# A retention layer in a decoder kernel: the steps behind the sums are placed in other slots

**Profiler page.** One profiled execution on the slowest core, in us unless ns is written; L12 is line 12 of the kernel. 1 busy time (PEld: TensorE's weight loads), 2 busy tenths in 40 slices (PEclk: granted clock), 3 DMA queues, 4 the chain that ended last, 5 costly groups with the idle time before them and its releaser, 6 DMA issues.

```text
span 1302.8 us, 45849 instructions
## 1 busy us (share of the span) xinstructions
PE 1043.9 (80%) x17645; PEld 742.8 (57%) x17645; DVE 909.0 (70%) x2367; ACT 815.2 (63%) x1864; POOL 926.1 (71%) x881
## 2 busy tenths in 40 slices
PE   5888888789889888898887888775889899998340
PEld 2555555555555554554544554555888899997000
DVE  4677777666777887767777777964556566664884
ACT  2455555588989886676776767533555566665455
POOL 4788888776666657667776667785677766666797
PEclk9999999897999998778888998867899999999555
DMA  5465332122222222122221221211223333332353
GB/s 158 130 189 151 83 87 67 54 64 62 72 79 79 81 62 69 50 80 76 67 70 42 71 72 55 70 38 37 58 71 78 80 99 99 99 96 78 120 146 96
DMA packets 132181, 108.61 MB, mean 83 GB/s; under 512 B 19563, under 2 KB 122476, under 8 KB 131932
## 3 DMA queue, kind: packets, MB, share of 16 engines
q1 hardware_dynamic: 123548, 88.29, 24.8%
q0 software_dynamic: 8416, 17.38, 4.2%
HBM read 41.58 MB, written 26.75 MB: 52 GB/s over the span
## 4 chain that ended last, share of the span: by engine, by line
PE 38%; ACT 16%; issue 15%; DVE 12%; POOL 12%; DMA 5%; SPq 1%; DVEq 1%; ACTq 0%; POOLq 0%
ACT Kz L686 7%; PE bank L1204 6%; PE bank L1213 6%; PE bank L546 4%; PE bank L442 3%; DMA xrow<-block_rows 3%; PE bank L549 3%; PE bank L611 3%; POOL Plo L766 2%; DVE P L838 2%; ACT P L725 2%; DVE st L870 2%; POOL block_rows L784 2%; POOL mrs L1385 2%; PE bank L449 2%
## 5 line engine op out<-in xcount | busy, mean ns | idle before, releaser
L766 POOL TENSOR_TENSOR Plo<-P 128x1024 f16<-128x1024 f32 x192 | 364.1, 1898 | 183.0 <-ACT P L725 152.3
L1256 POOL DMA_INDIRECT expert_rows<-yo,ix x135 | 169.3, 1254 | 87.2 <-DVE ix L1250 54.5
L1227 ACT ACTIVATE G<-bank,we 128x128 f32<-128x128 f32 x540 | 154.1, 368 | 84.6 <-PE bank L1204 84.6
L814 DVE TENSOR_REDUCE mx<-bank 128x16 f16<-128x1024 f32 x128 | 156.8, 1225 | 37.6 <-PE bank L464 36.9
L686 ACT ACTIVATE Kz<-kh,col 128x512 f16<-128x512 f16 x256 | 163.2, 715 | 0.1
L784 POOL DMA_INDIRECT block_rows<-xs,slots x128 | 136.9, 1069 | 36.3 <-issue 35.4
L1204 PE MATMUL bank<-hTb,we 128*128 128x128 f32 x1080 | 147.3, 281 | 9.4 <-ACT hTb L1220 9.4
L1213 PE MATMUL bank<-we,G 128*128 128x128 f32 x1080 | 147.2, 280 | 0.4 <-ACT G L1227 0.4
L509 PEld LDWEIGHTS bank<-Vh,P 64*128 64x128 bf16 x3072 | 121.7, 94 | 41.7 <-issue 27.9
L725 ACT ACTIVATE P<-bank 128x1024 f32<-128x1024 f32 x128 | 131.1, 1024 | 21.2 <-PE bank L486 20.9
L1238 DVE COPY we<-wx 128x1156 f32 x135 | 105.3, 780 | 54.7 <-issue 44.5
(11 more groups left out here) (187 smaller groups left out, 2194.0 us busy)
## 6 DMA issues: line engine op xcount, KB each, us to landing
Qz<-qh SPq DMA_DIRECT2D x192, 64.0 KB
Kst<-kh SPq DMA_DIRECT2D x192, 64.0 KB, 2.0
xrow<-block_rows SPq DMA_DIRECT2D x135, 65.0 KB
y_t<-expert_rows SPq DMA_DIRECT2D x16, 512.0 KB, 4.2
Qz<-ql SPq DMA_DIRECT2D x96, 64.0 KB
Kst<-kl SPq DMA_DIRECT2D x96, 64.0 KB, 2.0
xT<-xt SPq DMA_DIRECT2D x16, 256.0 KB, 2.9
xs<-x SPq DMA_DIRECT2D x16, 256.0 KB, 3.5
```

The costliest lines, as they stand in the source:

```text
L766: pool.tensor_tensor(Plo[n % 3][:, :], P32[n % 3][:, :], upper(n), ALU.subtract).then_inc(f_Pl.of(n), 1)
L814: dve.tensor_reduce(columns, bank[:, S_BANK:S_BANK + 2, :].rearrange("p r (j i k) -> p r j i k", i=2, k=S), AX_X, ALU.max, negate=True).th ...
L1227: i = act.activation(G[b][:, c, :], bank[:, 2 + p, c * P:(c + 1) * P], ACT.Gelu_apprx_tanh, bias=we[b][:, B1 + c:B1 + c + 1])
L1256: pool.indirect_dma_start(ydst[:, :], bass.IndirectOffsetOnAxis(ix2[s % 4][:, :], 0), yo[s % 4][:, :], None).then_inc(b_sc.of(s), 16)
```

**Old kernel.**

| | us |
|---|---|
| median of 3 runs | 1306.31 |
| lowest and highest run | 1303.31, 1313.96 |
| the profiled execution, time | 1304.11 |
| its span in the profile | 1302.8 |

**Task.**

```python
Q = (x @ Wq + bq).reshape(B, S, H, DH).transpose(0, 2, 1, 3)
K = (x @ Wk + bk).reshape(B, S, H, DH).transpose(0, 2, 1, 3)
V = (x @ Wv + bv).reshape(B, S, H, DH).transpose(0, 2, 1, 3)
scores = jnp.einsum('bhsd,bhtd->bhst', Q, K) / math.sqrt(DH)
retained = jnp.einsum('bhst,bhtd->bhsd', scores * mask, V)     # mask: 0.99 ** (i - j) below the diagonal
retained = retained.transpose(0, 2, 1, 3).reshape(B, S, D)
normed = (retained - mu) * jax.lax.rsqrt(var + LN_EPS) * gamma + beta
G = jax.nn.sigmoid(x @ Wg + bg)
...
x = _layernorm(x + (normed * G @ Wo + bo), axis=-1)
```

**Patch.** For the groups in the retention stage, the values projection V(g) stands at slot 0 of the next group instead of slot 3 of its own; its sum with the bias (V32) and the high part (Vh) are made in slot 1 and the low part (Vl) in slot 2, where all three were in slot 0. The turn moves from slot 1 to 2, its copy, the gate multiplication and the output projection from 2 to 3, the residual from slot 3 to slot 0 of the next group. The first norm has its statistics on VectorE in slot 0 (before: slot 3 ahead of it), its scale factors on GpSimd in slot 0 behind `Plo` (before: ahead of it), its normalisation on ScalarE in slot 1 (before: 0). The second norm's normalisation is in slot 3, before in slot 0 of the group behind, and both normalisations stand behind the gate in ScalarE's order. Where the group of the slot is not a retention group, the turn and the output projection stay where they were, but the first normalisation of a retention group is in slot 1 there too. The arithmetic is the same.

```diff
--- before.py
+++ after.py
@@ -367,6 +367,9 @@
     def begun(g):
         return 0 <= g < GROUPS
 
+    def retains(g):
+        return begun(g) and kind(g) == "ret"
+
     def last(g):
         return begun(g) and kind(g) == "self"
 
@@ -591,7 +594,7 @@
             for t in range(GT):
                 i = pe.matmul(bankB[0:32, t * P:(t + 1) * P], mx[m % 2][:, t, :], ident16[:, :], start=True, stop=True)
             i.then_inc(f_mT.of(m), 1)
-        if k == 1 and begun(g - 4):
+        if k == (2 if retains(g) else 1) and begun(g - 4):
             if begun(g - 1):
                 pe.wait_ge(*(f_V32 if kind(g - 1) == "ret" else f_Vl)(g - 1))
             else:
@@ -603,7 +606,7 @@
             else:
                 pe.wait_ge(*f_O(2 * (g - 4) + 1))
             pe_turn(bankB, O[g % 2]).then_inc(f_OT.of(g - 4), 1)
-        if k == 2 and begun(g - 4):
+        if k == (3 if retains(g) else 2) and begun(g - 4):
             pe.wait_ge(*f_OTs(g - 4))
             if kind(g - 4) == "ret":
                 pe.wait_ge(*f_OTg(g - 4))
@@ -611,17 +614,25 @@
                 i = pe.matmul(bankB[:, t * P:(t + 1) * P], OT[g % 2][:, t * P:(t + 1) * P], weights_of(g - 4)["O"],
                               start=True, stop=True)
             i.then_inc(f_out.of(g - 4), 1)
-        if k == 3 and begun(g):
-            if begun(g - 1):
-                pe.wait_ge(*f_Vl(g - 1))
+        if k == 0 and retains(g - 1):
+            if begun(g - 5):
+                pe.wait_ge(*f_r(g - 5))
+            elif begun(g - 2):
+                pe.wait_ge(*f_V32(g - 2))
+            pe_values(g - 1)
+        if k == 3 and begun(g) and not retains(g):
+            pe.wait_ge(*f_Vl(g - 1))
             if begun(g - 2) and kind(g - 2) != "ret":
                 pe.wait_ge(*f_mTs(softmaxed(g - 2)))
             if begun(g - 4):
                 pe.wait_ge(*f_r(g - 4))
-            for t in range(GT):
-                i = pe.matmul(bankB[:, t * P:(t + 1) * P], source_of(g)[:, t * P:(t + 1) * P], weights_of(g)["V"],
-                              start=True, stop=True)
-            i.then_inc(f_V.of(g), 1)
+            pe_values(g)
+
+    def pe_values(g):
+        for t in range(GT):
+            i = pe.matmul(bankB[:, t * P:(t + 1) * P], source_of(g)[:, t * P:(t + 1) * P], weights_of(g)["V"],
+                          start=True, stop=True)
+        i.then_inc(f_V.of(g), 1)
 
     def first_later(s):
 
@@ -733,11 +744,11 @@
 
     def act_slot(s):
         g, k = s // GT, s % GT
-        if k == 0 and begun(g - 1):
+        if k == 0 and begun(g - 1) and not retains(g - 1):
             act_values(g - 1)
         if k == 1 and begun(g - 2) and kind(g - 2) != "ret":
             act_maxima(g - 2)
-        if k == 2 and begun(g - 4):
+        if k == (3 if retains(g) else 2) and begun(g - 4):
             act_turned(g - 4)
         if k == 1 and CHOSEN.get(g, NG) < NG:
             act_turned_rows(CHOSEN[g])
@@ -751,9 +762,13 @@
             act_key_blocks(g, range(0, 4))
         if k == 3 and begun(g) and kind(g) != "ret":
             act_key_blocks(g, range(4, 8)).then_inc(f_Kz.of(softmaxed(g)), 1)
-        if k == 0 and begun(g - 4) and kind(g - 4) == "ret":
+        if k == 1 and retains(g - 4):
             act_normalise(0, g - 4, O[g % 2]).then_inc(f_On.of(g - 4), 1)
-        if k == 0 and begun(g - 6) and not last(g - 6):
+        if k == 1 and retains(g - 1):
+            act_values(g - 1)
+        if k == 3 and retains(g - 5):
+            act_normalise(1, g - 5, tiles_of(g - 5)).then_inc(f_y.of(g - 5), 1)
+        if k == 0 and begun(g - 6) and kind(g - 6) == "cross":
             act_normalise(1, g - 6, tiles_of(g - 6)).then_inc(f_y.of(g - 6), 1)
         if k == 0 and last(g - 5):
             act_normalise(1, g - 5, tiles_of(g - 5)).then_inc(f_y.of(g - 5), 1)
@@ -789,15 +804,15 @@
         if k == 1 and begun(g) and kind(g) != "self":
             pool.wait_ge(*(l_x(g) if kind(g) == "ret" else f_xT(softmaxed(g))))
             pool.tensor_tensor(tiles_of(g), tiles_of(g), brow("a_bo" if kind(g) == "ret" else "x_bo"), ALU.add).then_inc(f_xb.of(unmasked(g)), 1)
-        if k == 2 and begun(g - 4) and kind(g - 4) == "ret":
+        if k == (3 if retains(g) else 2) and retains(g - 4):
             pool.wait_ge(*f_OTs(g - 4))
             pool.tensor_tensor(OT[g % 2][:, :], OT[g % 2][:, :], gate[(g - 4) % 5][:, :], ALU.mult).then_inc(f_OTg.of(g - 4), 1)
         if k == 0 and last(g - 5):
             pool_rescale(1, g - 5)
-        if k == 0 and begun(g - 4) and kind(g - 4) == "ret":
-            pool_rescale(0, g - 4)
         if 0 <= s - LT < TILES:
             pool_low(s - LT)
+        if k == 0 and retains(g - 4):
+            pool_rescale(0, g - 4)
         if k == 2 and begun(g - 5) and not last(g - 5):
             pool_rescale(1, g - 5)
         if s in PLACED:
@@ -821,13 +836,14 @@
                                  op0=ALU.add, op1=ALU.subtract).then_inc(done.of(g), 1)
 
     def dve_values(g):
+
+        dve.wait_ge(*f_V(g))
+        dve.tensor_tensor(V32[:, :].rearrange("p (t d) -> p t d", d=P), bankB.rearrange("p (t d) -> p t d", d=P), brow("a_bv"),
+                          ALU.add).then_inc(f_V32.of(g), 1)
+
+    def dve_low_values(g):
         vh = Vh[g % 3][:, :, :, 0:2 * DH].rearrange("p t c e -> p (t c) e")
-        v = bankB
-        if kind(g) == "ret":
-            dve.wait_ge(*f_V(g))
-            dve.tensor_tensor(V32[:, :].rearrange("p (t d) -> p t d", d=P), bankB.rearrange("p (t d) -> p t d", d=P), brow("a_bv"),
-                              ALU.add).then_inc(f_V32.of(g), 1)
-            v = V32[:, :]
+        v = V32[:, :] if retains(g) else bankB
         dve.wait_ge(*f_Vh(g))
         dve.tensor_tensor(Vl[g % 3][:, :, :, :].rearrange("p t c e -> p (t c) e"), v.rearrange("p (c e) -> p c e", e=2 * DH),
                           vh, ALU.subtract).then_inc(f_Vl.of(g), 1)
@@ -942,16 +958,23 @@
 
     def dve_slot(s):
         g, k = s // GT, s % GT
-        if k == 0 and begun(g - 1) and kind(g - 1) != "ret":
-            dve_values(g - 1)
-        if k == 3 and begun(g - 4):
+        if k == 0 and begun(g - 1) and not retains(g - 1):
+            dve_low_values(g - 1)
+        if k == 0 and begun(g - 5) and retains(g - 1):
+            dve_residual(g - 5)
+        if k == 3 and begun(g - 4) and not retains(g):
             dve_residual(g - 4)
         if NG * GT <= s - LS < TILES:
             dve_maxima(s - LS)
         if 0 <= s - LT < NG * GT:
             dve_decayed(s - LT)
-        if k == 0 and begun(g - 1) and kind(g - 1) == "ret":
+        if k == 0 and retains(g - 4):
+            dve.wait_ge(*f_O(2 * (g - 4) + 1))
+            dve_scalars(0, g - 4, O[g % 2])
+        if k == 1 and retains(g - 1):
             dve_values(g - 1)
+        if k == 2 and retains(g - 1):
+            dve_low_values(g - 1)
         if k == 3 and begun(g):
             dve_low(g, f_qh, l_Q(g - 2), ql, qh, {"ret": "a_bq", "cross": "x_bq", "self": "k_zero"}[kind(g)], f_ql)
         if k == 2 and begun(g):
@@ -965,9 +988,6 @@
         if k == 3 and last(g - 4):
             dve.wait_ge(*f_r(g - 4))
             dve_scalars(1, g - 4, tiles_of(g - 4))
-        if k == 3 and begun(g - 3) and kind(g - 3) == "ret":
-            dve.wait_ge(*f_O(2 * (g - 3) + 1))
-            dve_scalars(0, g - 3, O[(g - 3) % 2])
         if s == GT * AT["self", 0]:
             dve_routing_constants()
         if k == 1 and last(g - 5) and s - LP < TILES:
```

**Predicted.** GpSimd was to bound the retention groups at 14.0 + 1.3 = 15.3 us instead of 16.0: 8.4 us over twelve, less 1 to 2 us behind, so 1306 less 7 is 1299 us, 8 times in 10 between 1285 and 1312.

**After the run.** New time over old: 1.0216, so slower.

| | us |
|---|---|
| before, median of 10 runs | 1307.72 (1300.79 to 1316.34) |
| after, median of 10 runs | 1337.05 (1328.0 to 1342.21) |
| ratio, 95% interval | 1.0216 (1.0176 to 1.0255) |
| span in the profile after | 1339.4 |

The kernel became 2.2% slower. The page after shows the same work: ScalarE, VectorE and GpSimd are busy within 5 us of before, TensorE 9 us longer, the span is 36.6 us longer. The clock row (PEclk) has 18 slices at 7 or 8 where it had 13.

What follows compares the result with a forecast made beforehand.

Steps and rivals of the forecast that it cites:

- the old chain: Retention stage: waits from first norm through statistics, decay multiplication, value copy and gate to K projection; should stop setting the 16.0 us period.
- GpSimd would set the period next, at 15.3 us: Retention groups: GpSimd works 14.0 us and stands idle about 1.3 us between gate multiplication work and the next, giving 15.3 us.
- TensorE with VectorE by themselves: Retention groups: these two engines alone were put near 14 to 15 us per group, the higher at granted clock 0.89.
- The limit that the forecast named: Retention groups: GpSimd, whose next gate multiplication needs output projection, residual and decay multiplication first; 15.3 us per group.
- the sum of 15.3: Retention group period: 14.0 us of GpSimd work plus 1.3 us of GpSimd idle time.
- the mixed groups would lose 1 to 2 us: Four groups behind the retention stage: turn stays in slot 1, first normalisation moves there too; 1 to 2 us lost altogether.
- The way to a slower end that the forecast named: Residual and low part of V stall VectorE, net 0.5 us lost per retention group; four mixed groups lose 1.5 each: 1318 us.
- the forecast gain: Retention stage: 0.7 us times twelve groups is 8.4 us, less 1 to 2 us behind it; 7 us off 1306.
- the loop of the forecast: Retention groups: gate multiplication, one Plo subtraction, then output projection, residual and decay multiplication before GpSimd's next one; GpSimd idle 1.3 us.

**Why the prediction was wrong.**

The forecast was 1299 us, 0.5% faster, from a retention period of 15.3 us instead of 16.0 and 1 to 2 us lost behind it. Measured was 1337 us, 2.2% slower. The main cause is the place of the two norms of the last retention groups in the slots that belong to cross and self attention groups: with these two norms put back, and nothing else, the kernel took 1.0026 of before instead of 1.0216.

**That the old chain would go: right for the statistics and the gate, not for the first normalisation.** In the retention stage TensorE waited 19.3 us for the decay multiplication and 1.6 us for the gate before, and has neither wait after. But the first normalisation is still in the chain that ended last, in every group: it stands ahead of the high part of V in ScalarE's order.

**That GpSimd would set the period next, at 15.3 us: wrong for this kernel.** It was busy 13.45 us in periods of 17.52 and has no part in the chain. The step that failed is the sentence that put TensorE with VectorE by themselves near 14 to 15 us. It counted each engine's busy time and did not follow slot 2, where VectorE now made the low part of V ahead of the low part of K. The Q projection waits for that of K, and TensorE idled 2.4 us for it per group, 26.2 us in eleven. With only the low part of K put first, the eleven periods went from 183.7 to 171.5 us (before: 175.7); with only the high part of V ahead of the first normalisation on ScalarE, to 171.1. So this wait cancels what the move brings in the retention stage, and without it the stage is shorter than before.

The limit that the forecast named is there once this wait is gone. With the high part of V first, the chain runs through gate multiplication, output projection, residual, decay multiplication and Plo, with 55% of it on GpSimd, and one turn of this loop, from gate multiplication to gate multiplication, took 15.46 us. That the sum of 15.3 is so near is in part luck: GpSimd worked 13.3 us per group there and not 14.0 (the forecast took the busier of two periods; the mean before was 13.7), and Plo waited 1.7 us and not 1.3.

**That the mixed groups would lose 1 to 2 us: wrong in size, and the main cause of the outcome.** In the six group periods in which cross and self attention groups share slots with the turn and the norms of the last retention groups (the mixed groups), the kernel lost 19.2 us (104.4 to 123.6). With both norms of these groups back in their places of before, and nothing else, they took 102.4 us and the whole kernel 1.0026 of before instead of 1.0216, while the retention stage stayed as slow as after. The forecast saw only the first norm, and took it for one slot's shift of little weight. But the turn kept its slot, so shift and turn fell into the same slot: TensorE waited 3.0 us for it. Over the six periods these waits took 11.2 us (1.7 before). Put back alone, this norm gave back 10.0 us, and these waits were gone. The second norm was overlooked: it moved from behind the value copy to ahead of it, behind 2.56 us of key blocks on ScalarE. TensorE waits for the low part of V, which needs that copy, and over the six periods these waits grew from 6.3 to 13.4 us. Put back alone, this norm gave back 7.2 us, and these waits were 6.7 us.

**The way to a slower end that the forecast named** had both places, the low part of V ahead of that of K and the mixed groups, and priced them at 0.5 us lost in each retention group and 1.5 us in each of four mixed groups: 1318 us. The retention price was near, 8.1 us over eleven periods, 0.7 each. Its other half, the residual that waits for the output projection on VectorE, hardly moved: 14.6 us in eleven groups before, 16.0 after. The mixed price was short, 6 us against 19.2.

**Where the forecast gain went.** With both norms of the mixed groups back, the low part of K ahead of that of V, and the high part of V ahead of the first normalisation, the kernel took 0.9912 (0.9875 to 0.9948) of before, 1300.25 against 1313.07 us. So the move to other slots does hold a gain, forecast at 0.5% and measured at 0.9%. Where it lies is only in part shown: the two traces are 3.4 us apart and the medians 12.8. In the traces the retention stage was 3.1 us shorter over eleven periods (0.3 each, not 0.7) and the six mixed periods 3.9, against 3.7 lost ahead of group 4, which no edit explains. What keeps the retention period at 15.7 us is open. The low part of K then waits 2.2 us per group for its high part, which ScalarE makes behind the first normalisation; and 31% of the chain is on GpSimd, in the loop of the forecast. Neither was tried by itself.

**The clock has a share in the retention stage, and its size stays open.** With only the first norm of the mixed groups put back, the retention stage has the changed kernel's orders, and TensorE's wait for the low part of K is as long (27.7 us in eleven groups), but that trace took 177.6 us for the eleven periods at a granted clock of 0.92, where the changed kernel took 183.7 at 0.86. So of the 12.2 us between the changed kernel and the one with the low part of K first (171.5 us at 0.91) about 6.1 are the wait at equal clock, and 6.1 go with the clock. The low clock is more frequent where the wait is. Four traces have the changed kernel's orders in the retention stage (the changed kernel, and the ones with either or both norms put back), and in 41 of their 44 groups the Q projection waits 2.3 to 2.6 us; there its two matmuls took over 1.9 us, where they take 1.13 at the full clock, in 18 of 44 groups. In the four other traces, before among them, it waits at most 1.02 us, and they took over 1.9 us in 4 of 44. So the low clock and the wait go together, but one trace per kernel does not tell how much of the 6.1 us the wait brought. At equal clock the changed retention stage is still 1.9 us slower than before (175.7 us at 0.92), so it shows no gain even then.

**What to carry to other kernels.**

When a step moves to another slot of a software pipeline, write out each engine's order within the slot anew and ask of each product which engine needs it first: here one step ahead of another on VectorE held TensorE for 2.4 us in each group, more than the shift saved. A shift under a condition ("only in this stage") needs its own look at the groups where the stages overlap: each step that moves while its consumer stays loses its slack. Busy time of an engine bounds the period from below only; the forecast has to follow the chain through the slot once around. An edit that removes the first wait may uncover the limit that was forecast, so read the chain of that kernel too, and not only its time.

**What the runs showed of the hardware.**

The low part of V is one VectorE instruction, and its time depended on GpSimd. With one input in PSUM it takes 0.69 us (`Vl<-bank,Vh`). With both inputs in SBUF (`Vl<-V,Vh`) it took 1.92 or 1.93 us in every steady group before, and 0.75 to 2.42 us after with a median of 2.41. In the kernel with the low part of K put first it took 0.68 us in a group where it started while GpSimd worked on four columns only. The timeline of this last kernel one group further, VectorE and then GpSimd:

```profile
198.60 0.97 DVE L849 TENSOR_TENSOR Vl<-V,Vh 128x512 f16<-128x512 f32 x1
```

```profile
195.27 3.75 POOL L781 TENSOR_TENSOR Plo<-P 128x1024 f16<-128x1024 f32 x2
```

GpSimd's Plo ends at 199.02 and the low part of V at 199.57, 0.55 us later; after, Plo ends at 171.02 and the low part of V at 171.56, 0.54 us later. It ends half a microsecond behind Plo whenever it starts within it. So in the changed kernel the low part of K stood behind GpSimd's Plo as well, although it reads nothing of it. The Trainium skill, "SBUF — State Buffer", section "Who interferes with whom", says that a VectorE instruction with two SBUF inputs contends with a GpSimd instruction that reads SBUF, and that the one that comes second is blocked until the first has ended. This case's trace agrees, with the 0.68 and the 2.23 us above. It goes the other way too: with the high part of V first, a Plo that started at 182.07, while the low part of V ran from 181.84 to 182.66, took 2.35 us where the free ones take 1.89. The 1.92 us in the trace before were such a blocked time and no cost of the work (Plo ends at 191.30, the low part of V at 191.85). Blocked time counts as busy: in the eleven steady periods VectorE was busy 130.4 us after and 115.3 us with the low part of K put first, with the same work.

The clock did not follow from one idle stretch. After, TensorE idled 2.38 us ahead of the Q projection of one group and 2.56 us ahead of that of another; the stretches behind show the granted clock at 0.50 (1.2 GHz) and 1.00 (2.4 GHz), and the two matmuls took 2.07 and 1.13 us (start:end, us, busy time by engine, clock, DMA):

```profile
172.20:176.40 4.20, 4.12 (x54) 2.42 (x55) 1.90 (x3) 1.02 (x3) 4.03 (x4) 0.50 0.33 96
...
207.00:209.40 2.40, 2.26 (x52) 1.35 (x52) 1.46 (x3) 0.69 (x1) 2.32 (x4) 1.00 0.20 55
```
